# A graph layer's node stage laid out in blocks of 128 nodes, with count products in chunks of 512

**Trace summary.** The page is one execution under the profiler, slowest core; times in us unless marked ns, Lnnn a source line. Parts: engine busy times, 40 slices in busy tenths (PEclk is TensorE's granted clock), DMA queues, the critical chain, the costliest instruction groups (busy, mean ns, idle before and its releaser), DMA issues. The chain is left out here.

```text
span 1561.2 us, 27730 instructions
## 1 busy us (share of the span) xinstructions
PE 1296.9 (83%) x5915; PEld 640.1 (41%) x5915; DVE 1079.7 (69%) x3210; ACT 669.6 (43%) x944; POOL 985.5 (63%) x877
## 2 busy tenths in 40 slices
PE   1399999999999899999999999999835888710999
PEld 1333333333333333333333333333315777710666
DVE  7157667776777577777767667677555999857782
ACT  0134334433443333444344334433319999323662
POOL 5377777777777777777777777777416989710000
PEclk9999999999999999999999999999867999955888
DMA  1245545554555455555545545555348998011000
GB/s 55 78 118 137 131 115 137 137 132 115 136 134 131 112 133 123 130 137 137 130 115 137 131 117 135 137 130 128 82 164 309 308 301 301 9 43 41 3 8 12
DMA packets 246297, 197.86 MB, mean 127 GB/s; under 512 B 185520, under 2 KB 193367, under 8 KB 239847
## 3 DMA queue, kind: packets, MB, share of 16 engines
q1 hardware_dynamic: 191303, 117.74, 27.1%
q10 hardware_dynamic: 29088, 52.97, 11.0%
q0 software_dynamic: 25856, 26.53, 9.2%
HBM read 140.14 MB, written 56.99 MB: 126 GB/s over the span
## 5 line engine op out<-in xcount | busy, mean ns | idle before, releaser
L436 POOL DMA_INDIRECT Z<-h_tab,idx x808 | 799.5, 989 | 276.9 <-issue 262.7
L582 PE MATMUL ps_tot<-hot_t,B_win 64*128 64x512 f32 x404 | 388.3, 1092 | 0.0
L470 DVE TENSOR_SCALAR hot_key<-iota_key,key 128x800 bf16<-128x800 int16 x808 | 357.4, 442 | 0.0
L619 PE MATMUL ps_cnt<-hot_key,hot_lo 128*128 128x416 bf16 (+1 forms) x1616 | 331.8, 365 | 0.0
L619 PEld LDWEIGHTS ps_cnt<-hot_key,hot_lo 128*128 128x128 bf16 x1616 | 162.9, 106 | 301.5 <-issue 215.6
L542 ACT ACTIVATE ZT<-ps_z 128x512 f32<-128x512 f32 x202 | 110.1, 594 | 373.7 <-PE ps_z L589 356.1
L594 PE MATMUL ps_tot<-ZT,w_edge 128*128 128x512 f32 x404 | 206.5, 635 | 39.3 <-ACT ZT L542 38.9
L497 DVE BATCH_NORM_STATS2 stats<-tot 128x512 f32 (+1 forms) x200 | 138.4, 692 | 128.6 <-ACT tot L557 126.5
L557 ACT ACTIVATE tot<-ps_tot 128x512 f32<-128x512 f32 x202 | 120.7, 597 | 235.1 <-PE ps_tot L582 235.1
L469 DVE TENSOR_SCALAR hot_lo<-iota_lo,lo_f 128x128 bf16<-128x128 int16 x808 | 219.6, 272 | 2.2
L549 ACT ACTIVATE count<-ps_cnt 128x416 f32 (+1 forms) x404 | 183.7, 509 | 80.1 <-DVE ps_cnt L482 58.2
(11 more groups left out here) (166 smaller groups left out, 938.4 us busy)
## 6 DMA issues: line engine op xcount, KB each, us to landing
total_d<-tot ACTq DMA_DIRECT2D x202, 256.0 KB
ring<-total_d SPq DMA_DIRECT2D x50, 1024.0 KB, 5.4
Z<-in_edge_attr SPq DMA_DIRECT2D x201, 128.0 KB
d_row<-in_dst SPq DMA_DIRECT2D x100, 256.0 KB
Z<-h_tab,idx POOLq DMA_INDIRECT x808
B_win<-b_tab SPq DMA_DIRECT2D x101, 32.0 KB
idx<-in_src SPq DMA_DIRECT2D x100, 4.0 KB
dst_at<-in_dst SPq DMA_DIRECT2D x100, 4.0 KB
```

The lines of the kernel that those rows point to most:

```text
L436: pool.indirect_dma_start(Z[:, u, s, 0:F], None, h_tab[:, :], bass.IndirectOffsetOnAxis(ap=idx[:, u, s:s + 1], axis=0)).then_inc(gathered[ ...
L470: done = nc.vector.tensor_scalar(hot_key[:, h, s, :], iota_key[:, :], key[:, u, 1, 4 * h + s:4 * h + s + 1], None, ALU.is_equal)
L582: return nc.tensor.matmul(ps_tot[h][:, :], B_win[:, place, :], edges, start=False, stop=stop)
L619: last = nc.tensor.matmul(ps_cnt[h][k][:, :, :], hot_lo[:, h, s, :], hot_key[:, h, s, a0 * WINH:b0 * WINH], start=(s == 0), stop=(s == 3))
```

**Starting point.**

| What | Value |
|---|---|
| median of three runs | 1561.64 us |
| profiled execution, its span | 1563.13 us, 1561.2 us |
| busy share of TensorE, VectorE, ScalarE, GpSimd | 83%, 69%, 43%, 63% |
| last sum of the edge stage, first instruction of the node stage | 1361.79 us, 1365.21 us |
| store of `g_tab` issued, `G` load issued | 1411.20 us, 1420.21 us |
| first count product, steady chunk of 375 nodes | 1446.20 us, 13.58 us (1507.02 to 1520.60) |
| one VectorE cast of 5625 counts, one ScalarE cast of 3750 | 10.3 us, 7.0 us |
| granted TensorE clock, 1383.6 to 1390.2 us | 0.50 |
| the same, 1446.2 to 1450.0, 1450 to 1470, 1510 to 1530 us | 0.59, 1.00, 0.90 |
| end of the opening stage's table stores issued, first edge load issued | 52.5 us, 61.44 us |

**Reference program.**

```python
h = relu(layernorm(x))
total = batch_norm(concat([h[src], h[dst], edge_attr_64]) @ W_full + b_full)   # over the edges
filter, core = split(total, 2)
update = segment_sum(sigmoid(filter) * softplus(core), dst, n)
x = x + softplus(h + batch_norm(update))                                       # over the nodes
h = relu(layernorm(x))
deg = segment_sum(1, dst, n);  dis = where(deg > 0, rsqrt(max(deg, 1)), 0)
x = x + segment_sum((h @ W)[src] * (dis[src] * dis[dst])[:, None], dst, n) + b
```

**Patch.** The node stage now holds node 128 t + p on partition p of block t throughout, which is the order in which the count products read their weights. `x` arrives already in this order as a further input, and `h_tab` is copied into it in memory at the start of the first edge stage. The normalisation is no longer an instruction of VectorE: each block is multiplied by a diagonal of scales, and a second product, ones by a diagonal of shifts, is added in the same accumulation. The three bf16 parts are formed in place, so the table is stored only on the path for which `counted_i` is 0. Counts are widened and multiplied in chunks of 512 consecutive nodes, ScalarE widens the whole first chunk during the node stage, and four parameter loads move into the opening stage. The two stages become one block of instructions, and the elementwise work goes in quarters and halves.

```diff
 # opening stage, SyncE
+                    sp.dma_start(gb2[:, 0:1], bn2_g.rearrange("(f a) -> f a", a=1)).then_inc(late_in, 16)
+                    sp.dma_start(gb2[:, 1:2], bn2_b.rearrange("(f a) -> f a", a=1)).then_inc(late_in, 16)
+                    sp.dma_start(b1_bc[:, :], b1.unsqueeze(0).to_broadcast([P, F])).then_inc(late_in, 16)
+                    for k in range(2):
+                        sp.dma_start(W1[k * F:(k + 1) * F, :], w1[:, :]).then_inc(late_in, 16)
                     sp.wait_ge(tabs_out, 32 + 16 * len(table_parts))
+                    sp.wait_ge(late_in, 80)
 # first edge stage, SyncE, ahead of its loads
+                    sp.dma_start(h_blocks[:, 0:whole, :], h_tab[0:whole * P, :].rearrange("(t p) f -> p t f", p=P)).then_inc(relaid, 16)
+                    sp.dma_start(h_blocks[0:N - whole * P, whole, :], h_tab[whole * P:N, :]).then_inc(relaid, 16)
 # node stage
-                    sp.wait_ge(g_ready, 1)
-                    sp.dma_start(g_tab.rearrange("(p t) f -> p t f", t=NT), T2[:, :, :]).then_inc(g_out, 16)
+                    sp.dma_start(X2[:, :, :], x_blocks[:, :, :]).then_inc(nodes_in, 16)
+                    sp.dma_start(H2[:, 0:HI - 1, :], h_blocks[:, 0:HI - 1, :]).then_inc(nodes_in, 16)
...
-                    step(nc.vector.tensor_scalar(U[:, :], agg[:, 0:N], ab[:, 0:1], ab[:, 1:2], ALU.mult, ALU.add))
+                    nc.vector.tensor_scalar(by_scale[:, :], ident[0:F + 1, 0:F + 1], ab[:, 0:1], None, ALU.mult).then_inc(diag, 1)
...
+                    nc.vector.tensor_scalar(by_shift[:, :], ident[0:F, 0:F + 1], ab[0:F, 1:2], None, ALU.mult).then_inc(diag, 1)
...
-                            last = nc.tensor.transpose(ps_v[c][:, t, :], nodes[:, 7 * c + t, :], ident[0:F + 1, 0:F + 1])
+                    for q, (t0, t1) in enumerate(quarters):
+                        for t in range(t0, t1):
+                            nc.tensor.matmul(ps_v[q][:, t - t0, :], agg[:, t * P:(t + 1) * P], by_scale[:, :], start=True, stop=False)
+                            last = nc.tensor.matmul(ps_v[q][:, t - t0, :], ones_f[:, :], by_shift[:, :], start=False, stop=True)
+                        last.then_inc(v_ps, 1)
...
+                            nc.vector.tensor_tensor(T1[:, t0:t1, :], ps_v[q][:, :, 0:F], H2[:, t0:t1, :], ALU.add).then_inc(node_r, 1)
...
+                        nc.vector.scalar_tensor_tensor(T2[:, t0:t1, :], T1[:, t0:t1, :], 0.0, per_node(ROWS, t0, t1), ALU.max, ALU.mult).then_inc(g_r, 1)
+                    for h, (t0, t1) in enumerate(halves2):
+                        v.wait_ge(hi_r, h + 1)
+                        nc.vector.tensor_tensor(T1[:, t0:t1, :], T2[:, t0:t1, :], G_hm[:, t0:t1, 0, :], ALU.subtract).then_inc(rest_r, 1)
+                    for h, (t0, t1) in enumerate(halves2):
+                        v.wait_ge(mid_r, h + 1)
+                        nc.vector.tensor_tensor(G_l[:, t0:t1, :], T1[:, t0:t1, :], G_hm[:, t0:t1, 1, :], ALU.subtract).then_inc(lo_r, 1)
 # ScalarE
+                    a.preload_act_table_set("sqrt_and_others")
+                    for t0 in (0, 5):
+                        convert(0, t0, t0 + 5)
+                    a.wait_ge(small, 3)
+                    nc.scalar.activation(mv2[:, 3:4], mv2[:, 2:3], ACT.Sqrt).then_inc(rstd2, 1)
...
+                    convert(0, 20, HI).then_inc(cvt_a, 1)
...
 # counts
-            TC = 3
-            CHUNK = TC * NP
+            DST = 512
+            chunks2 = [(c, min(DST, N - DST * c)) for c in range(-(-N // DST))]
...
-                return count[:, part, 0:N].rearrange("q h (p t) -> q h t p", t=NT)[:, :, t0:t0 + k, :]
+                return count[:, part, c * DST:c * DST + chunks2[c][1]]
...
-                    nc.tensor.matmul(ps_o[c % 2][:, t, :], by_t(agg2, t0 + t, 1).rearrange("f a p -> f (a p)"), W1[:, :], start=True, stop=False)
-                    last = nc.tensor.matmul(ps_o[c % 2][:, t, :], by_t(agg2_l, t0 + t, 1).rearrange("f a p -> f (a p)"), W1[0:F, :], start=False, stop=True)
+                    last = nc.tensor.matmul(ps_o[c % 2][0:m, t, :], hm[:, t * P:t * P + m], W1[0:hm.shape[0], :], start=True, stop=lo is None)
+                    if lo is not None:
+                        last = nc.tensor.matmul(ps_o[c % 2][0:m, t, :], lo[:, t * P:t * P + m], W1[0:F, :], start=False, stop=True)
...
-                T_V = 15
+            T_V = 12
```

More of the change, by code:

```diff
@@ L375, in build_gnn @@
             hot_ready, win_used, tail_set = sem("hot_ready"), sem("win_used"), sem("tail_set")
+            relaid = sem("relaid")
             tot_ps, tot_sb, tot_bn = sem("tot_ps"), sem("tot_sb"), sem("tot_bn")
@@ L427, in _ @@
                     when_fits(sp, stage)
+                    sp.wait_ge(relaid, 32)
                 @block.gpsimd
@@ L1043, in build_gnn @@
             stats2 = sb("stats2", [F, NSTAT, 6], fp32, st)
[L1044 to L1047, removed]
+            quarters = [(0, 7), (7, 14), (14, 21), (21, HI)]
+            halves2 = [(0, 14), (14, HI)]
+            LAST = N - (HI - 1) * P
@@ new lines, in build_gnn @@
+            DST = 512
+            chunks2 = [(c, min(DST, N - DST * c)) for c in range(-(-N // DST))]
+            blocks_of = [(c * (DST // P), -(-n // P)) for c, n in chunks2]
+            T_V = 12
+            cnt_b = sb("cnt_b", [P, 2, HI, DST], bf16, st)
+            hm_sb, lo_sb = sb("hm_sb", [2 * F, 2, DST], fp32, st), sb("lo_sb", [F, 2, DST], fp32, st)
+            scaled = sb("scaled", [P, 2, DST // P, F], fp32, st)
+            bank_o = [psum(f"bank_o{k}", [P, 512], st) for k in range(2)]
@@ new lines, in build_gnn @@
+            bank_hm = [psum(f"bank_hm{k}", [P, 512], st) for k in range(2)]
+            ps_l = [psum(f"ps_l{k}", [F, 512], st) for k in range(2)]
+            ps_row = psum("ps_row", [1, P], st)
+            banks_v = [bank_o[0], bank_o[1], bank_hm[0], bank_hm[1]]
+            ps_v = [banks_v[q][:, 0:(b - a) * (F + 1)].rearrange("p (t f) -> p t f", f=F + 1) for q, (a, b) in enumerate(quarters)]
+            ps_o = [bank_o[k][:, 0:(DST // P) * F].rearrange("p (t f) -> p t f", f=F) for k in range(2)]
@@ new lines, in build_gnn @@
+            R, idx2 = sb("R", [P, 2, SLOTS, F], fp32, st), sb("idx2", [P, 2, SLOTS], i32, st)
+            sums = WindowSums("c", st, None, F, psum("c_ps", [F, WIN], st)[:, :])
+            sums.into = cnt_b[:, :, :, :].bitcast(fp32).rearrange("p b t e -> p (b t e)")
+            general_sums = sums.into
+            pad_set, ones_set2 = sem("pad_set"), sem("ones_set2")
+            nodes_in, small, rstd2, exp2_r = sem("nodes_in"), sem("small"), sem("rstd2"), sem("exp2_r")
+            diag, v_ps, v_used, deg_r, dis_r, row_r, row_ps, counted = (sem(n) for n in ("diag", "v_ps", "v_used", "deg_r", "dis_r", "row_r", "row_ps", "counted"))
@@ new lines, in build_gnn, with counts_of, counts_into, output_products @@
+            idx2_in = [sem(f"idx2_in{u}") for u in range(2)]
+            rows_in = [sem(f"rows_in{u}") for u in range(2)]
+            rows_used, idx2_set = sem("rows_used"), sem("idx2_set")
+            def counts_of(part, c):
+                return count[:, part, c * DST:c * DST + chunks2[c][1]]
+            def counts_into(part, c):
+                return cnt_b[:, c % 2, part, 0:chunks2[c][1]]
+            def output_products(pe, c, hm, lo):
+                if c >= 2:
+                    pe.wait_ge(o_mul, c - 1)
+                n = chunks2[c][1]
+                for t in range(blocks_of[c][1]):
+                    m = min(P, n - t * P)
+                    last = nc.tensor.matmul(ps_o[c % 2][0:m, t, :], hm[:, t * P:t * P + m], W1[0:hm.shape[0], :], start=True, stop=lo is None)
+                    if lo is not None:
+                        last = nc.tensor.matmul(ps_o[c % 2][0:m, t, :], lo[:, t * P:t * P + m], W1[0:F, :], start=False, stop=True)
+                last.then_inc(o_ps, 1)
@@ new lines, in output_sums @@
+            def output_sums(v, c):
+                t0, k = blocks_of[c]
+                m = min(P, chunks2[c][1])
+                at = (slice(0, m), slice(t0, t0 + k), slice(None))
+                v.wait_ge(o_ps, c + 1)
+                nc.vector.tensor_tensor(scaled[0:m, c % 2, 0:k, :], ps_o[c % 2][0:m, 0:k, :],
+                                        nrow[0:m, DIS, t0:t0 + k].unsqueeze(2).to_broadcast([m, k, F]), ALU.mult).then_inc(o_mul, 1)
+                v.wait_ge(o_mul, c + 1)
+                if c == 0:
+                    v.wait_ge(out_r, 1)
+                nc.vector.tensor_tensor(H2[at], H2[at], scaled[0:m, c % 2, 0:k, :], ALU.add).then_inc(o_sb, 1)
@@ L1051, in _ @@
                 def _(sp):
[L1052 to L1056, removed]
@@ L1069, in _ @@
[L1069 to L1095, removed]
-                    step(nc.vector.tensor_scalar(U[:, :], agg[:, 0:N], ab[:, 0:1], ab[:, 1:2], ALU.mult, ALU.add))
[L1098 to L1123, removed]
-                    step(nc.vector.reciprocal(nrow[:, 5, :], nrow[:, 4, :]))
```

(142 more changed lines are left out.)

204 lines of the change are left out of this document (76 added, 128 removed).

**Effect.** Change in run time: -2.7%.

The changed kernel takes 1521.12 us (median of four runs, 1516.97 to 1522.82) against 1562.76 us before: a ratio of 0.9732, 95% interval 0.9694 to 0.9769, 41.6 us less. The two profiled spans differ by 40.7 us, 1561.2 and 1520.5 us, and the table splits this at six points of the work that both kernels pass.

What follows compares the result with a forecast made beforehand. TensorE was taken to end the kernel, idling before the count products, then busy until the last store. 1562 - 34 (node stage) - 23 (count products) + 7 (added work) = 1512 us, range 1490 to 1536.

Steps and rivals of the forecast that it cites:

- the direction: Whole kernel: faster by over 1% at chance 0.95, within 1% at 0.03, slower by over 1% at 0.02.
- the count products: Stage after the node stage: 83 us plus some 4 us at the lower clock, against 110 us, 23 us saved.
- the node stage: Between edge stage and count products: early load and block layout let count products start near 1412 us, 34 us earlier.
- the added work: Ahead of the first edge loads: the relaid table and five small loads delay the edge stage by about 7 us.
- the folded products: Node stage: 100 normalising TensorE records of 65 columns at about 0.2 us each, 20 us from near 1374 us.
- the chain of VectorE and ScalarE work behind it: Node stage: the rest of this chain, halved and overlapped, adds some 18 us before the count products.
- the parameters: Node stage: loading them early removes the 10.69 us wait.
- chunks of 512: Count products: 50 count records 11.1 us, 16 output records on contiguous weights about 2.4 us; 13.5 us a chunk.
- The way to a slower kernel: Count products: clock stays lower throughout, 25.6 us a chunk, 156 us, ending near 1580 us; slower by over 1%: 0.02.

**Why the prediction was right, and where its sum was wrong.**

**The main cause.** The kernel is 41.6 us faster mainly for two reasons. First, the stretch from the scaled rows to the first count product shrank from 35.0 to 2.1 us, since the rows stay where the count products read them. Of these 32.9 us the trip through memory is 12.5: with a store and a load put back the first count product came that much later. Most of the rest is the order on VectorE, read from the trace alone: the reloaded rows had arrived by about 1426 us, but two casts of counts, 20.3 us together, held VectorE for another 14.6 us, until 1440.6 us, before it could split the rows. Second, the output products read contiguous weights: the stage of count products went from 115.0 to 93.0 us, and with the stride of 25 elements alone put back it took 112.9 us and the kernel 1537.7 us. A smaller gain is that the scaling began 9.1 us earlier. Against these stands the fold of the normalisation into TensorE, which costs 25.1 us from the first node instruction to the first count product: with the fold alone undone the kernel took 1491.8 us against 1521.1.

**Right: the direction, the range and the count products.** 1512 us was forecast, with 1490 to 1536 as the range, and 1521.1 was measured. The count products were to save 23 us and saved 22.0. A count record of 512 columns was put at 0.223 us and a steady one takes 0.22; a chunk at 13.5 us and it takes 13.92, mainly because 16 output records at 0.18 us make 2.9 us in place of 2.4. (13.5 us times 6.1 chunks is 82 us and not 83, which changes nothing.) The sum is 9 us off because the node stage won about 11 us less than forecast, while the added work cost 2.3 us less.

**Wrong: the folded products, 20 us forecast and 30.9 measured.** This is the term that was mis-sized, and it makes the node stage win 23.4 us instead of 34; the chain of VectorE and ScalarE work behind it was put at 18 us and took 19.3. The price of about 0.2 us a record came from the opening stage, where a record with 128 columns took 0.24 us, and was lowered for 65 columns. But the folded records took 0.31 us, more than the wider ones. They ran with the clock granted at 0.50, its level of 1.2 GHz, for all 30.9 us, though TensorE showed no idle time. It was not the idle time ahead of them: with 44 products run just before, the clock was 1.00 when they began, a record took 0.18 us, and after some 20 records it was at 0.5 again; that saved 2.7 us. The Trainium skill, page "TensorE: Matmul & The Clock Gate", section "Part 1: The HAM clock gate", says that the throttled state is the default and that activity releases it; the fall from 1.00 to 0.50 within the 10.9 us without work ahead of the products agrees, and the run with products ahead adds that a busy share of nearly 1 in the profile can still end in the lower state.

The level of the clock does not explain the difference in price, as the opening's 0.24 us seems to belong to the lower level too. The windows print 1.00 there, but the trace has no record of the clock before 80.6 us; in the run with the fold undone, whose trace has it at full from 37.6 us, the same eight opening products took 1.04 us in place of 1.91. So a folded record costs 0.31 us against 0.24 at the lower level, and 0.18 against 0.13 at the full one. What makes it dearer with half the columns, and why these products don't hold the clock, no run tested. Even the forecast 20 us were more than what the fold replaced: scaling on VectorE and 25 transpositions took 8.1 us before.

**Right in size, wrong in reason: the parameters.** The forecast took the 10.69 us for which VectorE waited for parameters ahead of the scaling as the price of a late load. With the loads put back in the node stage the wait was 2.77 us and the first product 3 us later. About 1.1 us of the difference is that ScalarE now widens counts ahead of the square root, so that VectorE begins to wait later. The rest, 6.8 us by which the parameters arrived earlier, goes with the loads in front of them: the same two tables moved at 137 GB/s with a DMA share of 0.34 while they lay on 125 partitions, and at 285 GB/s with a share of 0.77 on 128. The Trainium skill, page "DMA: Bandwidth & Descriptors", section "Why a DMA increments its semaphore by 16 and not by 1", states that the number of engines is the largest up to 16 that divides the outer sizes, which makes 5 for 125 and 16 for 128. By an estimate from that page's rule the share on 125 partitions would be 5/16, 0.31, which fits the 0.34 that the trace shows before. No run changed the partitions alone.

**Half right in its reason: chunks of 512.** The forecast gave the contiguous weights their part, but it also priced the chunk by its 512 columns, and counted every chunk after the first at the full clock without saying why the lower clock behind each group of output products would go. With chunks of 384 the kernel took 1517.8 us and a node 27.4 ns against 27.2, with the clock at 1.00: the size did nothing. What mattered is the stride: a weight load with the stride made a record 0.31 us instead of 0.18 at the full clock, and lowered the clock behind each group of output products. The Trainium skill, page "SBUF — State Buffer", section "Door 1: The DMA port swizzle", says that accesses which leave a 16-byte line at each step pay for it; a stride of 25 floats does, and the 0.31 against 0.18 us agrees.

**Over-priced: the work added ahead of the edge stage.** 7 us were forecast for the copy of the table and five small loads. The first edge load came 4.4 us later and the last sum of the edge stage 4.7 us later. With the five loads moved back out of the opening stage the first edge load came 1.0 us earlier, so most of the 4.4 us, by difference, is the copy.

**The way to a slower kernel did not happen.** A clock at the lower level through all count products was the strongest rival. They had 1.00 in the steady chunks, apart from the start of the first chunk and one fall at 1454 us that cost 1.7 us (7.03 in place of 5.34 us for one group). The low clock came, but in the folded products, where the forecast had not put it.

**What to carry to other kernels.**

Before an elementwise step is folded into products, count the records it makes on TensorE and price them at both levels of the clock: here 1.9 us on VectorE and 25 transpositions were cheaper by 25.1 us than 100 small fp32 records. A price taken from another stage carries that stage's clock, and where the trace has no record of the clock, a printed 1.00 says nothing. One order that serves loads, weights and products can pay twice: here it removed a trip through memory and let weights be read contiguously, while the size of the chunk did nothing. A wait that the profile puts down to a transfer can be the price of what is queued in front of it: here moving the parameter loads alone was worth 3 us of a 10.69 us wait.

**What the runs showed of the hardware that was not expected.**

- TensorE, given fp32 products of 65 columns that alternate their weights, fell from a granted clock of 1.00 to 0.5 after some 20 records of them, and stayed there while it was busy in 24.64 of 24.70 us.
- An fp32 record with 65 columns and 128-column weights took 0.31 us at half clock, where a record of the opening stage with 128 columns and 125-column weights took 0.24 us ahead of any record of the clock, and 0.13 us once it was on record as full.
- 25 fp32 transpositions at half clock took 2.94 us with contiguous weights (1371.51 to 1374.45 us), and 6.10 us with weights at a stride of 25 elements.
- VectorE widened 6144 contiguous bytes to bf16 in 3.35 us, 0.55 ns each, and 5625 bytes at a stride of 25 in 10.3 us, 1.84 ns each. ScalarE took 5.74 us for 6656 contiguous bytes, 0.86 ns each, and 7.0 us for 3750 strided ones, 1.86 ns each.
